# A delta-rule stage with beta turned on TensorE and a column-wise inversion, attention tiles by falling length, and weights loaded a stage ahead

## The edit

Beta no longer travels through DRAM: in the layout stage GpSimd spreads it, TensorE turns it by a product with a constant, and ScalarE keeps it with both signs as `rates`. The scores take the negative rate as they leave the accumulator, so the multiplication over the whole array goes, and the wait for keys and values moves to the stage that applies the inverse. The 64 reads are issued by SyncE at the end of the layout stage. The inversion goes column by column: each step multiplies one column by one finished row and adds the products to all rows below. Attention goes through the tiles by falling length over all batch elements, and begins with 64 bfloat16 products of constants. Weights have tiles of their own and are loaded one stage ahead.

```diff
         return self.cst[:, _C[name][0]:_C[name][1]]
 
 
+class Weights:
+
+
+    def __init__(self, nc, ctx, name, shape, source):
+        self.tile = ctx.enter_context(nc.sbuf_tensor(f"w_{name}", shape, F32))
+        self.ld = ctx.enter_context(nc.semaphore(f"w_{name}_loaded"))
+        self.source = source
+
+    def load(self, sp):
+        whole = self.tile[tuple(slice(None) for _ in self.tile.shape)]
+        sp.dma_start(whole, self.source).then_inc(self.ld, 16)
+
+
 def opener(nc, ctx, phase):
...
         stats = sb("stats", [P, NT, 6])
         shift = sb("shift", [P, NT])
         block = ctx.enter_context(nc.Block())
+
+        @block.sync
+        def _(sp):
+            for w in ahead:
+                w.load(sp)
 
         @block.scalar
         def _(act):
...
         p_vb = [ps(f"p_vb{i}", [P, 512]) for i in range(2)]
         block = ctx.enter_context(nc.Block())
 
-        @block.sync
-        def _(sp):
-            sp.dma_start(wall[:, :, :], w_in).then_inc(w_ld, 16)
-            sp.wait_ge(w_ld, 16)
-
         @block.vector
...
                                   AX.X, ALU.add).then_inc(ss_ok, 1)
                 dve.wait_ge(tanh_ok, n + 3)
 
-                dve.tensor_scalar(kvb[:, ds(n, 1), :, 2 * DH], th[:, k % 2, :], 0.5, 0.5,
+                dve.tensor_scalar(beta[:, ds(n, 1), :].rearrange("p o h -> p (o h)"), th[:, k % 2, :], 0.5, 0.5,
                                   ALU.mult, ALU.add).then_inc(b_out, 1)
...
         lim, root, rec, scal = sem("lim"), sem("root"), sem("rec"), sem("scal")
         n_ok, t_ps, k_back, st_d = (sem(n) for n in ("n", "t_ps", "k_back", "st"))
         taken = [sem("taken_act"), sem("taken_dve")]
+        bx_ok, bt_ps, rate_ok = sem("bx"), sem("bt_ps"), sem("rate")
         kq = sb("kq", [P, 2, 2, D])
+        bx = sb("bx", [P, 2, H, C])
+        p_b = ps("p_b", [P, G, NC_])
         p_t = [[ps(f"p_t{i}{hg}", [P, 4, P]) for hg in range(HG)] for i in range(2)]
         flat = norms[:, :, :].rearrange("p t h -> p (t h)")
         block = ctx.enter_context(nc.Block())
...
         @block.tensor
         def _(pe):
             pe.sem_inc(t_ps, 2)
+            pe.sem_inc(bt_ps, 2)
             with pe.Fori(0, TB) as tb:
                 for b in range(B):
                     n, u = tb * B + b, b % 2
+                    pe.wait_ge(bx_ok, n + 1)
+                    for hg in range(HG):
+                        last = pe.matmul(p_b[:, b * HG + hg, ds(tb * CT, CT)], bx[:, u, hg * HP:(hg + 1) * HP, :],
+                                         st.c("heads"), start=True, stop=True)
+                    last.then_inc(bt_ps, 1)
                     pe.wait_ge(n_ok, 2 * n + 2)
                     for s in taken:
                         pe.wait_ge(s, 2 * n + 1)
...
             with act.Fori(0, TB) as tb:
                 for b in range(B):
                     take(act, tb, b, 0)
+            act.wait_ge(bt_ps, NT + 2)
+            for k, sign in enumerate((1.0, -1.0)):
+                act.activation(rates[:, k].rearrange("p (c g) -> p c g", g=G), p_b[:, :, :].rearrange("p g c -> p c g"),
+                               ACT.Copy, scale=sign * DH ** 0.5).then_inc(rate_ok, 1)
 
         @block.gpsimd
         def _(pool):
...
             with pool.Fori(0, TB) as tb:
                 for b in range(B):
                     n, u, t = tb * B + b, b % 2, tb + b * TB
+                    pool.wait_ge(bt_ps, n + 1)
+                    pool.tensor_tensor(bx[:, u], beta[:, ds(t, 1), :].rearrange("p o h -> p (o h)").unsqueeze(2)
+                                       .to_broadcast([P, H, C]),
+                                       st.c("eye16").unsqueeze(1).to_broadcast([P, H, C]), ALU.mult).then_inc(bx_ok, 1)
                     pool.wait_ge(n_ok, 2 * n + 1)
                     pool.tensor_copy(kvb[:, ds(t, 1), :, 0:DH],
                                      kq[:, u, 0, :].rearrange("p (h d) -> p h d", d=DH)).then_inc(k_back, 1)
...
                              kvb[:, :, :, :].rearrange("p (b t) h w -> p b t (h w)", b=B)[:, :, tb, :]
                              ).then_inc(st_d, 16)
             sp.wait_ge(st_d, 16 * TB)
+            back = kvb_dram.rearrange("(b c j) (g h) w -> h j c b g w", b=B, j=C, g=HG)
+            for h in range(HP):
+                for b in range(B):
+                    for hg in range(HG):
+                        sp.dma_start(mkv[h * C:(h + 1) * C, :, b * HG + hg, C:C + KVW],
+                                     back[h, :, :, b, hg, :]).then_inc(mkv_ld, 16)
...
-            sp.wait_ge(ld_d, 16 * HP * G)
 
         @block.scalar
         def _(act):
...
             def take(n, u):
                 dve.wait_ge(s_ps, n + 3)
                 dve.tensor_tensor(att_c[:, :, :, ds(n, 1)].rearrange("p g j o -> p g (j o)"), p_s[u][:, :, 0:C],
-                                  st.c("mask_a").unsqueeze(1).to_broadcast([P, G, C]), ALU.mult).then_inc(a_out, 1)
+                                  rates[:, 1, ds(G * n, G)].unsqueeze(2).to_broadcast([P, G, C]),
+                                  ALU.mult).then_inc(a_out, 1)
                 dve.tensor_tensor(mkv[:, ds(n, 1), :, 0:C].rearrange("p o g i -> p (o g) i"), p_s[u][:, :, C:2 * C],
                                   st.c("mask_m").unsqueeze(1).to_broadcast([P, G, C]), ALU.mult).then_inc(m_out, 1)
 
             pipeline(dve, NC_, 2, (0, expand_k), (1, take))
-            dve.wait_ge(a_out, NC_)
-            dve.wait_ge(ld_d, 16 * HP * G)
-            dve.tensor_tensor(att[:, :, :].rearrange("p j (c g) -> p j c g", g=G),
-                              att[:, :, :].rearrange("p j (c g) -> p j c g", g=G),
-                              mkv[:, :, :, C + 2 * DH].unsqueeze(1).to_broadcast([P, C, NC_, G]),
-                              ALU.mult).then_inc(scaled, 1)
 
         @block.tensor
         def _(pe):
...
                         last = pe.transpose(bank[half * NB + jb][:, j, :],
                                             att[:, jb * JB + j, half * P:(half + 1) * P], st.c("ident"))
                     last.then_inc(t_ps, 1)
-            pe.wait_ge(rows, C - 1)
             pe.wait_ge(one, C)
-            for half in range(2):
-                pe.wait_ge(out_a, (half + 1) * NB // 2)
-                pe.wait_ge(out_v, (half + 1) * NB // 2)
-                for ib in range(NB):
+            pe.wait_ge(out_a, NB)
+            pe.wait_ge(out_v, NB)
+            for ib in range(NB):
+                pe.wait_ge(rows, ib * JB + JB - 1)
+                for half in range(2):
                     for i in range(JB):
                         last = pe.transpose(bank[half * NB + ib][:, i, :],
                                             tt[:, ib * JB + i, half * HP:(half + 1) * HP, :], st.c("ident"))
...
             dve.wait_ge(out_a, NB)
             dve.wait_ge(out_v, NB)
             dve.wait_ge(one, C)
-            for i in range(1, C):
-                terms = prod[:, :, 0:i, 0:i]
-                if i > 1:
-                    dve.wait_ge(rows, i - 1)
-                dve.tensor_tensor(terms, au[:, :, i, 0:i].unsqueeze(2).to_broadcast([P, HC, i, i]),
-                                  tt[:, 0:i, :, 0:i].rearrange("p m h j -> p h j m"), ALU.mult).then_inc(products, 1)
-                dve.wait_ge(products, i)
-                dve.tensor_reduce(tt[:, i, :, 0:i], terms, AX.X, ALU.add).then_inc(rows, 1)
+            for m in range(C - 1):
+                below = C - 1 - m
+                terms = prod[:, :, 0:below, 0:m + 1]
+                shape = [P, HC, below, m + 1]
+                if m > 0:
+                    dve.wait_ge(rows, m)
+                dve.tensor_tensor(terms, au[:, :, m + 1:C, m].unsqueeze(3).to_broadcast(shape),
+                                  tt[:, m, :, 0:m + 1].unsqueeze(2).to_broadcast(shape), ALU.mult).then_inc(products, 1)
+                dve.wait_ge(products, m + 1)
+                rest = tt[:, m + 1:C, :, 0:m + 1].rearrange("p i h j -> p h i j")
+                dve.tensor_tensor(rest, rest, terms, ALU.add).then_inc(rows, 1)
             for n in range(2 * NB):
-                half, ib = n // NB, n % NB
+                ib, half = n // 2, n % 2
                 dve.wait_ge(back, n + 1)
-                beta = mkv[:, :, :, C + 2 * DH].rearrange("p c g -> p (c g)")[:, half * P:(half + 1) * P]
-                dve.tensor_tensor(att[:, ib * JB:(ib + 1) * JB, half * P:(half + 1) * P], bank[n][:, :, :],
-                                  beta.unsqueeze(1).to_broadcast([P, JB, P]), ALU.mult).then_inc(b_out, 1)
-
-
-def phase_delta_wy(nc, st, kqt, mkv, att, xt):
+                dve.tensor_tensor(att[:, ib * JB:(ib + 1) * JB, half * P:(half + 1) * P], bank[half * NB + ib][:, :, :],
+                                  rates[:, 0, half * P:(half + 1) * P].unsqueeze(1).to_broadcast([P, JB, P]),
+                                  ALU.mult).then_inc(b_out, 1)
+
+
+def phase_delta_wy(nc, st, kqt, mkv, mkv_ld, att, xt):
 
 
     with ExitStack() as ctx:
...
         def _(act):
```

(105 more changed lines are left out.)

67 lines of the change are left out of this document (17 added, 50 removed).

## The computation

```python
def _delta_rule(q, k, v, beta):
    def step(S, inp):
        qt, kt, vt, bt = inp
        v_pred = jnp.einsum('bhk,bhkv->bhv', kt, S)
        delta = (vt - v_pred) * bt[..., None]
        S = S + kt[..., None] * delta[:, :, None, :]
        ot = jnp.einsum('bhk,bhkv->bhv', qt, S)
        return (S, ot)
    ...
# first attention (x is [4, 512, 256] float32, 16 heads of 16)
v = silu(h @ Wv); q, k = l2n(h @ Wq), l2n(h @ Wk); q = q * dh ** -0.5
beta = sigmoid(h @ Wb)
o = _delta_rule(q, k, v, beta)
o = o * rsqrt(mean(o * o, -1) + EPS) * o_norm_weight
... @ Wo
# first feed-forward: 64 experts, 6 for each token, and a shared one (SwiGLU, 176 wide)
# second attention: causal softmax with rotary embedding, 16 heads of 16
scores = jnp.where(causal, jnp.finfo(scores.dtype).min, scores)
pattern = jax.nn.softmax(scores, axis=-1)
# second feed-forward: silu(gate) * up, 1024 wide, the 2 largest of each 4 kept, down
x = x + _layernorm(_L0_attn_ref(_layernorm(x), ...))
x = x + _layernorm(_L0_ffn_ref(_layernorm(x), ...))
x = x + _layernorm(_L1_attn_ref(_layernorm(x), ...))
x = x + _layernorm(_L1_ffn_ref(_layernorm(x), ...))
```

## The kernel as it stood

| what | value |
|---|---|
| median of 3 runs | 1691.95 us (1691.03 to 1692.84) |
| the profiled execution | 1705.32 us, span 1703.6 us |
| PE busy | 1266.4 us (74%) |
| DVE busy | 900.2 us (53%) |
| ACT busy | 567.1 us (33%) |
| POOL busy | 608.1 us (36%) |
| mean granted TensorE clock | 0.825 |

### Its profile

How to read it: one execution, slowest core, us unless ns; L and a number is a source line. 1 busy time by engine, 2 the same in 40 slices (tenths; PEclk the granted TensorE clock), 3 DMA queues, 4 the chain that set the end, 5 groups by cost and what they waited for, 6 DMA issues and landing times. The chain is left out here.

```text
span 1703.6 us, 50838 instructions
## 1 busy us (share of the span) xinstructions
PE 1266.4 (74%) x17045; PEld 900.3 (53%) x17046; DVE 900.2 (53%) x3040; ACT 567.1 (33%) x1477; POOL 608.1 (36%) x668
## 2 busy tenths in 40 slices
PE   4755105887544839999999992496999999289994
PEld 2445104775332317777777771264666756156663
DVE  3464595645889004454444444644455544366664
ACT  3521001433431103333333330342443435333333
POOL 0010101364137735666666662451111111134443
PEclk9955555998756959999999996695988969599997
DMA  2079700000013769999998666000000000100001
GB/s 79 0 127 65 130 0 3 0 1 6 1 59 133 255 207 277 241 230 236 231 233 197 108 101 172 20 1 7 2 1 2 2 1 2 74 1 0 0 0 49
DMA packets 120954, 138.70 MB, mean 81 GB/s; under 512 B 43680, under 2 KB 105504, under 8 KB 120608
## 3 DMA queue, kind: packets, MB, share of 16 engines
q1 hardware_dynamic: 67920, 78.75, 19.2%
q0 software_dynamic: 27648, 34.21, 12.1%
q10 hardware_dynamic: 25296, 24.59, 4.9%
HBM read 140.88 MB, written 56.38 MB: 116 GB/s over the span
## 5 line engine op out<-in xcount | busy, mean ns | idle before, releaser
L1319 POOL DMA_INDIRECT sum_dram<-ex_y,ex_idx x160 | 249.2, 1558 | 162.0 <-DVE ex_y L1438 105.5
L1379 PE MATMUL ex_p_gv<-ex_w,ex_xt 128*128 x640 | 217.3, 462 | 0.0
L1390 PE MATMUL ex_p_y<-ex_w,ex_ht 128*128 x640 | 164.1, 379 | 0.0
L1433 DVE TENSOR_TENSOR ex_h<-ex_sg,ex_p_gv 128x176 f32<-128x176 f32 x160 | 54.1, 338 | 183.6 <-ACT ex_sg L1412 183.6
L1390 PEld LDWEIGHTS ex_p_y<-ex_w,ex_ht 128*128 128x128 f32 x640 | 121.4, 190 | 41.6
L1770 ACT ACTIVATE at_pt<-at_p_r 128x1024 f32<-128x1024 f32 (+3 forms) x128 | 90.0, 704 | 133.2 <-PE at_p_r L1846 127.7
L1723 POOL TENSOR_SCALAR_AFFINE_SELECT at_pt<-at_pt 128x512 f32<-128x512 f32 x64 | 40.8, 637 | 252.6 <-ACT at_pt L1770 252.6
L1379 PEld LDWEIGHTS ex_p_gv<-ex_w,ex_xt 128*128 128x128 f32 x640 | 109.9, 192 | 34.5 <-issue 0.9
L1846 PE MATMUL at_p_r<-at_q,ad_kt 32*128 32x128 f32 x1280 | 123.6, 330 | 3.2 <-DVE ad_qa L1742 3.0
L1735 DVE TENSOR_REDUCE at_off<-at_p_r 128x2 f32<-128x768 f32 (+2 forms) x96 | 66.1, 689 | 97.5 <-PE at_p_r L1815 97.2
L1846 PEld LDWEIGHTS at_p_r<-at_q,ad_kt 32*128 32x128 f32 x1280 | 97.6, 220 | 28.8 <-issue 17.7
(11 more groups left out here) (264 smaller groups left out, 2677.0 us busy)
## 6 DMA issues: line engine op xcount, KB each, us to landing
ex_w<-in_w_x SPq DMA_DIRECT2D x160, 608.0 KB
ex_xs<-xs_dram ACTq DMA_DIRECT2D x160, 134.5 KB, 4.0
xs_dram<-zeros SPq DMA_DIRECT2D x65, 134.5 KB, 3.1
kvb_dram<-kvb SPq DMA_DIRECT2D x4, 1088.0 KB
mkv<-kvb_dram SPq DMA_DIRECT2D x64, 68.0 KB
sum_dram<-zeros SPq DMA_DIRECT2D x8, 538.0 KB, 5.2
cb_more<-sum_dram SPq DMA_DIRECT2D x8, 512.0 KB
sum_dram<-ex_y,ex_idx POOLq DMA_INDIRECT x160
```

The source lines that it names most:

```text
L1319: pool.indirect_dma_start(sum_dram[k % NS], bass.IndirectOffsetOnAxis(idx[k % YB][:, 0:1], 0), y[k % YB][:, :], None, compute_op=ALU.add). ...
L1379: last = pe.matmul(p_gv[k % 2][:, 0:2 * FE], xt[:, k % 2, c, :], w_[:, ds(w, 1), c * 2 * FE:(c + 1) * 2 * FE].rearrange("p o f -> p (o f)" ...
L1390: last = pe.matmul(p_y[k % 2][:, 0:D], ht[:, k % 2, c, :], w_[:, ds(w, 1), own].rearrange("p o f -> p (o f)"), start=c == 0, stop=c == KF - 1)
```

## Timing with the edit

The edit saved 3.1% of the run time.

The changed kernel takes 1639.13 us (1638.19 to 1642.48, four runs) against 1692.17 us (1691.03 to 1692.84, four runs) for the kernel before: ratio 0.9691, 95% interval 0.9674 to 0.9708, or 53 us faster. Measured again on another chip the ratio was 0.9726 (0.9687 to 0.9765), 46 us.

What follows compares the result with a forecast made beforehand. Every stage ends at a barrier all engines join, so the change is a sum over stages: +29 + 4 - 25 - 4 - 9 - 4 - 14 = -23 us, giving 1668 us, 8 in 10 between 1646 and 1688.

Steps and rivals of the forecast that it cites:

- the beta products: Delta rule, behind the inversion: the beta product would read a contiguous operand, -4 us.
- the loss by the reload: Between layout and scores: 64 key and value transfers issued ahead of the layout barrier delay the scores, net +29 us.
- the gain of the inversion: Delta rule's inversion: column by column forms 10880 products per partition instead of 19840, 34 us in all, -25 us.
- the order's: Attention: one descent in tile length removes three returns to long tiles, about -14 us, an estimate.
- The layout loop: Layout stage: the new beta products add about 4 us to its loop, an estimate.
- the warming products: Start of attention: 64 products fill the wait that the weights free; no term of their own in the sum.
- The rival that long tiles in a row stay at the low clock: Attention loses 20 us; with the inversion's add at the strided rate, about 1705 us; slower was given 0.09.
- Weights ahead: Feed-forward start: about 9 us of the 28.2 us wait are exposed and would go, -9 us.
- The other loads: Loads other than the feed-forward weight, issued ahead: about -4 us.

## Looking back

### Why the direction was right and the size less than half

**The main cause.** The kernel gains 46 to 53 us by three things. The delta rule ends 18.7 us earlier (14 to 17 in four other traces): the inversion takes 28.9 in place of 60.1 us and the beta products shrink, but 54.4 us of idle time ahead of the scores take most of that back. The order of the attention tiles brings 18 us: set alone into the kernel before, it gave 1671.3 us, a ratio of 0.9894 (0.9856 to 0.9933). The feed-forward weight that is now there in time brings 8.8 us. The forecast was 1668 us, a gain of 23. The steps that failed are sizes: the loss by the reload was put at 29 us and was 18, the gain of the inversion at 25 and was 31, and the order's at 14 and was timed at 18. The layout loop and the warming products cost 7 us more than was put down for them, and some 6 to 13 us of the gain stay without a shown cause.

**The reload ahead of the barrier: the mechanism right, the term mis-sized.** The prediction held that 64 transfers issued at the end of the layout stage hold its barrier, for a net loss of 29 us. They do: from 116.0 to 173.5 us the compute engines stand still but for 0.06 us, and with the issues put back under the score products the kernel took 1601.5 us, a ratio of 0.9489 to the kernel before, where the changed kernel has 0.9691 and 0.9726. But the prediction took 65.4 us for the issues from the trace of before, and they took 54.9 us. Rows of keys and values had become shorter, 32 floats in place of 34, as beta no longer travels. Against +54.4 stand 36.0 us of wait and whole-array product that went: net +18.4 us. This term was wrong by 11 us in this trace, the largest miss of the sum. In four other traces with the issues at this place they took 57.5 to 60.0 us, which leaves a miss of some 5 to 8.

**The inversion: right, under-sized.** Forecast -25, measured -31.2. The count of products (16 x 680 in place of 16 x 1240) held, but the price of one was set too high. The add was taken to be strided and given up to 1.8 ns an element, with 5 us of fixed cost on top; it took as long as the product. VectorE in the kernel after (start, us, instruction), then the row-wise product of the kernel before:

```profile
235.24 1.23 DVE L636 TENSOR_TENSOR di_prod<-di_au,di_tt 128x1024 f32<-128x1024 f32 x1
236.49 1.22 DVE L640 TENSOR_TENSOR di_tt<-di_tt,di_prod 128x1024 f32<-128x1024 f32 x1
...
249.84 0.41 DVE L636 TENSOR_TENSOR di_prod<-di_au,di_tt 128x240 f32<-128x240 f32 x1
```

```profile
208.14 1.90 DVE L614 TENSOR_TENSOR di_prod<-di_au,di_tt 128x1024 f32<-128x1024 f32 x1
```

From 1.23 us for 1024 elements and 0.41 for 240 come, as an estimate, 1.05 ns an element and 0.16 us an instruction. So the 5 us of fixed cost were right for 30 instructions, and both prices of an element, 1.16 and up to 1.8 ns, too high. The row-wise product of the same 128x1024 took 1.90 us: there the sum ran along an operand that lay strided, and here every innermost run that is written or added is contiguous. No run changed the layout alone, so that this is the cause is read from the two traces.

**The beta products and the layout loop: one right, one too low.** The product behind the inversion went from 9.4 to 4.8 us, forecast -4. The layout loop was given +4 for the new beta work and lost 7.3 us. The loop takes its 16 tiles in pairs, and in each pair TensorE now forms the beta product of the second tile ahead of that tile's transposes, for which VectorE waits. TensorE and VectorE in the first pair after, then VectorE before:

```profile
79.51 1.09 PE L438 MATMUL dl_p_t<-cst,dl_kq 128*128 128x128 f32 x4 [4.98 <-DVE dl_kq L413]
80.42 1.02 PE L430 MATMUL dl_p_b<-cst,dl_bx 128*128 128x8 f32 x4
81.30 1.09 PE L438 MATMUL dl_p_t<-cst,dl_kq 128*128 128x128 f32 x4
```

```profile
82.54 0.49 DVE L392 COPY kqt<-dl_p_t 128x128 f32 x2 [1.28 <-PE dl_p_t L438]
```

```profile
83.50 0.49 DVE L377 COPY kqt<-dl_p_t 128x128 f32 x2 [0.37 <-PE dl_p_t L417]
```

The wait of 0.37 us has become 1.28, and so in all eight pairs: 8 x 0.91 = 7.3 us, the whole loss. VectorE's own work slows as well, and that costs nothing. Groups of GpSimd and VectorE in the layout stage after, and VectorE's timeline in its first steps:

```profile
L462 POOL TENSOR_TENSOR dl_bx<-beta,cst 128x256 f32<-128x256 f32 x15 | 10.6, 707 | 0.1
L413 DVE TENSOR_TENSOR dl_kq<-q_raw,norms 128x256 f32 x16 | 10.0, 627 | 0.0
```

```profile
78.85 0.42 DVE L413 TENSOR_TENSOR dl_kq<-q_raw,norms 128x256 f32 x1
79.72 0.84 DVE L413 TENSOR_TENSOR dl_kq<-q_raw,norms 128x256 f32 x1
```

The same product takes 0.42 us in the first step and 0.84 in the next, and 627 ns on average where it took 415 before, while GpSimd spreads beta in instructions of 0.7 us. The slow product ends at 80.56 us, 0.7 us before the transposes that need it begin, and VectorE's wait for the first tile of the pair is shorter by as much (0.21 us in place of 0.62). No run took the beta product off TensorE or its spreading off GpSimd, so both links are read from the traces alone. The Trainium skill, "SBUF — State Buffer", section "SBUF: two separate sides", has VectorE and GpSimd share a pair of ports that one instruction holds to its end, also for a VectorE operation with two inputs in SBUF against a GpSimd operation that reads SBUF. The 0.42 and 0.84 us agree with that.

**The order: right in size, with half of its reason.** Forecast -14, timed -18 with an interval of 11 to 24 us. The reason given, returns from short to long tiles that let the clock fall, is what the traces show, with two corrections. Some 6 us are no matter of the clock: with the old order put back into the changed kernel TensorE stands idle for 18.1 us of attention, and with falling length for 12.5, as it waits for VectorE at each return; the other 8.6 us of the 14.3 between those two traces are longer busy time, at a mean granted clock of some 0.93 in place of 0.97. And the fall is a chance at each return, not a certainty. In the first trace of the kernel before the clock fell at all three returns and attention took 299.1 us; in two traces of the changed kernel with the old order it fell at one, and attention took 269.6 and 268.6. In the five traces with tiles by falling length it took 254.5 to 263.0 us. The rival that long tiles in a row stay at the low clock has fallen: in these five they ran at 1.00 from 20 to 36 us on.

**The warming products: in the trace a loss instead of nothing.** The 64 products of constants ahead of attention were said to fill a wait that the weights free. With the weights there, 4.17 us were left of a wait of 6.80 us, so the 6.53 us of products put the first scores 4 us later. TensorE's timeline in the kernel after shows why the clock was not kept:

```profile
1137.95 6.53 PE L1808 MATMUL at_p_m<-cst_bf 128*128 128x128 bf16 x64 [4.17 <-PEq L129]
1144.41 1.14 PE L1819 MATMUL at_p_r<-ad_kt,ad_qt 32*128 32x512 f32 x8
1148.81 1.14 PE L1819 MATMUL at_p_r<-ad_kt,ad_qt 32*128 32x512 f32 x8 [3.25 <-DVE ad_qa L1745]
...
1153.20 2.09 PE L1819 MATMUL at_p_r<-ad_kt,ad_qt 32*128 32x512 f32 x8 [2.99 <-DVE ad_qa L1745]
```

The first two groups of scores run at the full clock; between them TensorE waits some 3 us a step for VectorE, and the third takes twice the time. In all four traces with the products the third group runs at half the clock: the fill of the pipeline lets it fall again. Without the products the kernel took 1639.28 us in another set of runs, ratio 0.9718 (0.9636 to 0.9801), not to be told from the changed kernel.

**Weights ahead: right.** Feed-forward -9 forecast, -8.8 measured: TensorE now waits 19.4 us for VectorE at the start of that stage and no longer 28.2 us for the weight. The other loads were given -4; the starts of the projection (-1.9) and of the delta rule's output (-2.9) come to -4.8.

**What stays open.** With the order at its timed 18 us, the stages above add up to some 40 us, or 36 to 39 with the longer issues of the other traces, and the two measurements say 46 and 53. The interval reaches 6 to 7 us either way on the second chip, so part of the rest may be nothing. One candidate was not tried by itself: the half-clock stretch with which attention begins lasted 41 and 34 us in the two traces where its weight is still loaded at the start of the stage, and 11 to 28 us in the six where it comes ahead. With tiles by falling length, attention took 263.0 us with that load at its start, and 254.5 to 260.3 without, so it may hold 3 to 8 us. The rest of the gain on the first chip has no cause that a run shows.

### What to carry to other kernels

A barrier of all engines counts an engine that only issues transfers: 64 issues put ahead of one cost as long as they take to issue, here 55 to 60 us, even if nobody needs the data yet, so put them behind the barrier, under work that runs anyway. Count the elements and look at which operand is contiguous before pricing a loop turned inside out: fewer elements at a lower price halved the inversion. Where TensorE waits for another engine at each step back from a short tile to a long one, order the tiles so that there is no such step; products of constants ahead of a pipeline that still had to fill brought nothing here. And follow a wait to the engine that ends it: in the layout loop the slowed instruction was plain to see, and the time went elsewhere.

### What was not expected of the hardware

- Issuing one transfer of 512 rows took SyncE 1.02 us with rows of 136 bytes and the scores running beside it (65.4 us / 64), 0.86 to 0.94 us with rows of 128 bytes and all compute engines idle (54.9 to 60.0 / 64), and 0.79 us with the scores running beside it (50.7 / 64). So busy engines don't slow it. Beside the scores the bytes fell by 6% and the issue by 23%, so the length of the rows, or where they begin, counts for more than the bytes. The Trainium skill, "DMA: Bandwidth & Descriptors", section "How a descriptor splits into AXI transactions", charges extra beats for a descriptor that doesn't begin at a multiple of 256 bytes. The direction agrees, though no run here parts the length of a row from its start.
- One and the same gap of TensorE, 0.46 and 0.68 us around a return to a long tile, let the granted clock fall in some places and not in others, and attention with the old order ranged from 268.6 to 299.1 us. Between the 269.6 us with the old order in the changed kernel and the 299.1 of the kernel before, TensorE's idle time hardly differs (18.1 and 17.6 us) and its busy time does by 30.0 us. Of the 29.5 us, 10.6 fall ahead of the first return, in the slow start, and 18.9 behind the returns. So two traces of one order can lie some 19 us apart by the clock at the returns; the order's worth had to be timed.
